# The first attention's weights, rotary tables and bias are loaded into a shared on-chip buffer during the GRU recurrence

**Profile.** How to read it: one execution, slowest core, us unless ns; L and a number is a source line. 1 busy time by engine, 2 the same in 40 slices (tenths; PEclk the granted TensorE clock), 3 DMA queues, 4 the chain that set the end, 5 groups by cost and what they waited for, 6 DMA issues and landing times. The chain is left out here.

```text
span 3256.7 us, 102195 instructions
## 1 busy us (share of the span) xinstructions
PE 2799.2 (86%) x39174; PEld 2131.6 (65%) x39174; DVE 1926.3 (59%) x7151; ACT 1349.7 (41%) x3564; POOL 727.6 (22%) x1669
## 2 busy tenths in 40 slices
PE   7999999999996769888447677777889899999997
PEld 3599999999994336665222222222679799999996
DVE  4377777777773145553626556666263377777774
ACT  3243443443442224444123455555422255555553
POOL 0022222222222430000111000000007144444442
PEclk9955555555556979999777888988689899999998
DMA  3000000000002546552284644462301289999986
GB/s 130 1 0 0 0 0 0 0 0 0 0 0 101 96 73 58 45 50 22 79 166 122 74 65 54 53 71 36 120 14 47 94 232 237 237 237 237 237 237 154
DMA packets 175498, 275.14 MB, mean 84 GB/s; under 512 B 19816, under 2 KB 101992, under 8 KB 173272
## 3 DMA queue, kind: packets, MB, share of 16 engines
q1 hardware_dynamic: 151224, 217.99, 30.5%
q0 software_dynamic: 23104, 49.36, 8.6%
q10 hardware_dynamic: 1056, 6.29, 0.5%
HBM read 207.56 MB, written 69.43 MB: 85 GB/s over the span
## 5 line engine op out<-in xcount | busy, mean ns | idle before, releaser
L1399 PE MATMUL e_gu<-x_hi,gu_hi 128*128 128x256 f32 x1512 | 430.1, 284 | 14.6 <-DVE d_lo L1630 7.2
L1399 PE MATMUL e_gu<-x_hi,gu_lo 128*128 128x256 f32 x1512 | 429.6, 284 | 0.0
L1399 PE MATMUL e_gu<-x_lo,gu_hi 128*128 128x256 f32 x1512 | 428.1, 283 | 0.0
L1244 DVE TENSOR_REDUCE neg_max<-c_s 128x1 f32<-128x512 f32 x512 | 319.7, 683 | 163.2 <-PE c_s L1310 162.9
L1178 ACT ACTIVATE probs<-c_t 128x512 f32<-128x512 f32 x512 | 273.4, 601 | 224.5 <-PE c_t L1319 224.5
L410 PE MATMUL ps_r<-h,w_lo 128*128 128x8 f16 x4096 | 332.4, 169 | 0.0
L414 PE MATMUL ps_n<-h,w_hi 128*128 128x16 f16 x4096 | 331.5, 174 | 0.0
L410 PE MATMUL ps_n<-h,w_lo 128*128 128x8 f16 x4096 | 326.7, 168 | 0.0
L1310 PE MATMUL c_s<-k_st,q_st 99*128 99x512 bf16 x512 | 210.3, 414 | 132.1 <-DMA k_st<-key_bias 91.0
L414 PE MATMUL ps_z<-h,w_hi 128*128 128x16 f16 x4096 | 317.9, 174 | 0.0
L414 PE MATMUL ps_r<-h,w_hi 128*128 128x16 f16 x4096 | 314.3, 174 | 0.0
(11 more groups left out here) (270 smaller groups left out, 7036.2 us busy)
## 6 DMA issues: line engine op xcount, KB each, us to landing
raw_gu<-w_gate_up SPq DMA_DIRECT2D x49, 1408.0 KB, 6.3
raw_d<-w_down SPq DMA_DIRECT2D x49, 512.0 KB, 7.2
q_st<-q_parts SPq DMA_DIRECT2D x96, 256.0 KB, 10.8
q_parts<-parts SPq DMA_DIRECT2D x32, 384.0 KB, 2.8
k_st<-k_parts SPq DMA_DIRECT2D x48, 256.0 KB
raw_d<-w_down SPq DMA_DIRECT2D x49, 192.0 KB, 7.2
v_pad<-v_sb SPq DMA_DIRECT2D x8, 1024.0 KB, 5.1
k_parts<-parts SPq DMA_DIRECT2D x20, 384.0 KB, 2.5
```

The source lines that it names most:

```text
L1244: nc.vector.tensor_reduce(neg_max[l % 2][:, i:i + 1], ps_s[RING[i]][:], AX_X, ALU.max, negate=True)\
L1399: mm = pe.matmul(into[0:rows, half * TILE:(half + 1) * TILE], a[:, k, off:off + rows], b[:, k, :], start=(k == 0 and n == 0), stop=(k == K ...
```

**Timings so far.**

| | us |
|---|---|
| median of 3 executions | 3247.59 |
| lowest, highest | 3240.77, 3255.87 |
| profiled execution, span from its first to its last instruction (the page gives no other time of it) | 3256.7 |
| PE busy in the profiled execution | 2799.2 (86%) |
| DVE busy | 1926.3 (59%) |
| ACT busy | 1349.7 (41%) |

**Reference program.**

```python
x = x + attn(gru(cond, x, W_ih, W_hh, b_ih, b_hh), Wq, Wk, Wv, Wo, b_out)  # x: 8 x 256 x 512, f32
x = x + ffn(cond2(x, cond, Wq2, Wk2, Wv2, b2), gate_w, w_gate_up, w_down, shared_gate_up, shared_down)
# gru: 256 steps; h_new = (1 - z) * n + z * h with gates from x W_ih + h W_hh
# attn: causal, 32 query heads on 8 key heads of 16, rotary tables; ctx @ Wo + b_out
# cond2: masked attention over the 256 channels, 16 heads, per batch
# ffn: 16 routed experts (top 4 of 2 of 4 groups) and 2 shared ones
```

**Patch.** The GRU's `w_stage` becomes a buffer `stage` that is opened once for the whole kernel. Once the last split of the raw weights is done, SyncE loads the first attention's four weights, two tables and bias into it, counted by a new semaphore `s_aw`. At the head of the first attention only `swap` is loaded ahead of `x1`; PE and DVE wait for those eight loads (128 counts), and DVE waits for `x1` (144) after the projections, where the bias is added to it. The issue of `x1` waits for the 128 counts. The second attention's weights, mask and probabilities and some buffers of the experts' phase are views of `stage` as well.

```diff
-def gru_phase(nc, seqT, xT, h0T, w_ih, w_hh, b_ih, b_hh):
+WALL = KC * D
+def attention_weights(stage):
+    w = Buffers()
+    w.wq, w.wo = (stage[:, i * WALL:(i + 1) * WALL].rearrange("p (k n) -> p k n", k=KC) for i in range(2))
+    at = 2 * WALL
+    w.wk, w.wv = (stage[:, at + i * KC * P:at + (i + 1) * KC * P].rearrange("p (k n) -> p k n", k=KC) for i in range(2))
+    at += 2 * KC * P
+    w.cos, w.sin = (stage[:, at + i * T:at + (i + 1) * T] for i in range(2))
+    at += 2 * T
+    w.bout = stage[:, at:at + D]
+    return w
+def gru_phase(nc, seqT, stage, xT, h0T, w_ih, w_hh, b_ih, b_hh, w_q, w_k, w_v, w_o, b_out, rope_cos, rope_sin, s_aw):
...
-        w_stage = sb("w_stage", [P, KC, GATES * D])
+        w_stage = stage[:, :].rearrange("p (k n) -> p k n", k=KC)
...
+            sp.wait_ge(s_prep, PREP + len(SPLITS))
+            w = attention_weights(stage)
+            for to, of in ((w.wq, w_q), (w.wk, w_k), (w.wv, w_v), (w.wo, w_o)):
+                sp.dma_start(to, of.rearrange("(k p) n -> p k n", p=P)).then_inc(s_aw, 16)
+            sp.dma_start(w.cos, rope_cos).then_inc(s_aw, 16)
+            sp.dma_start(w.sin, rope_sin).then_inc(s_aw, 16)
+            sp.dma_start(w.bout, b_out.partition_broadcast(P)).then_inc(s_aw, 16)
...
-def first_attention(nc, seqT, x1, x, w_q, w_k, w_v, w_o, b_out, rope_cos, rope_sin, rope_swap):
+def first_attention(nc, seqT, stage, s_aw, x1, x, rope_swap):
...
-            for to, of in ((wq, w_q), (wk, w_k), (wv, w_v), (wo, w_o)):
-                sp.dma_start(to[:], of.rearrange("(k p) n -> p k n", p=P)).then_inc(s_w, 16)
-            sp.dma_start(cos[:], rope_cos).then_inc(s_w, 16)
-            sp.dma_start(sin[:], rope_sin).then_inc(s_w, 16)
-            sp.dma_start(swap[:], rope_swap).then_inc(s_w, 16)
-            sp.dma_start(bout[:], b_out.partition_broadcast(P)).then_inc(s_w, 16)
+            sp.dma_start(swap[:], rope_swap).then_inc(s_aw, 16)
+            sp.wait_ge(s_aw, 128)
             sp.dma_start(x1[:, :].rearrange("p (i d) -> p i d", d=D),
-                         x.rearrange("b (i p) d -> p (b i) d", p=P)).then_inc(s_w, 16)
+                         x.rearrange("b (i p) d -> p (b i) d", p=P)).then_inc(s_aw, 16)
...
-            dve.wait_ge(s_w, 144)
+            dve.wait_ge(s_aw, 128)
...
             x1v = x1[:, :].rearrange("p (i d) -> p i d", d=D)
+            dve.wait_ge(s_aw, 144)
             nc.vector.tensor_tensor(x1v, x1v, bout[:, None, :].broadcast_to((P, B * QT, D)), ALU.add).then_inc(s_prep, 1)
...
-            pe.wait_ge(s_w, 144)
+            pe.wait_ge(s_aw, 128)
...
-        wq, wk, wv = (sb(n, [P, CC, C2]) for n in ("w2q", "w2k", "w2v"))
+        room = iter(stage[:, i * T2:(i + 1) * T2] for i in range(12))
+        wq, wk, wv = (next(room).rearrange("p (k n) -> p k n", k=CC) for _ in range(3))
...
-        mask = sb("mask", [P, T2])
+        mask = next(room)
...
-        probs = [sb(f"probs2{i}", [P, T2]) for i in range(8)]
+        probs = [next(room) for _ in range(8)]
...
-        s.raw_gu0, s.raw_d0 = sb("raw_gu0", [P, KC, 2 * I]), sb("raw_d0", [P, NCH, D])
+        s.raw_gu0 = stage[:, 0:KC * 2 * I].rearrange("p (k n) -> p k n", k=KC)
+        s.raw_d0 = stage[:, KC * 2 * I:KC * 2 * I + NCH * D].rearrange("p (k n) -> p k n", k=NCH)
+        s.last = stage[:, 6144 - 256:6144]
+        s.spare = [stage[:, KC * 2 * I + i * D:KC * 2 * I + (i + 1) * D] for i in range(NCH, NCH + 3)]
...
-        rows_sb = [sb(f"rows_sb{i}", [P, D]) for i in range(2)]
-        zeros = sb("zeros", [P, D])
+        rows_sb, zeros = s.spare[0:2], s.spare[2]
...
-        pair = sb("pair", [P, TOPK, TILES, 2], U32)
+        pair = s.last[:, 0:TOPK * TILES * 2].bitcast(U32).rearrange("p (k i o) -> p k i o", k=TOPK, i=TILES)
```

More of the change, by code:

```diff
@@ L216, in _ @@
         def _(act):
-            act.dma_start(w_stage[:], w_ih.rearrange("(k p) n -> p k n", p=P)).then_inc(s_w, 16)
+            act.dma_start(w_stage, w_ih.rearrange("(k p) n -> p k n", p=P)).then_inc(s_w, 16)
             def first_part(what):
@@ L230, in _ @@
             act.wait_ge(s_prep, PREP + GATES)
-            act.dma_start(w_stage[:], w_hh.rearrange("(k p) n -> p k n", p=P)).then_inc(s_w, 16)
+            act.dma_start(w_stage, w_hh.rearrange("(k p) n -> p k n", p=P)).then_inc(s_w, 16)
             for blk in range(NBLK):
@@ L476, in first_attention @@
         hs = seqT[:, :].rearrange("p (c n) -> p c n", c=KC)
-        wq, wo = (sb(n, [P, KC, D]) for n in ("wq", "wo"))
-        wk, wv = (sb(n, [P, KC, P]) for n in ("wk", "wv"))
+        w = attention_weights(stage)
+        wq, wo, wk, wv, cos, sin, bout = w.wq, w.wo, w.wk, w.wv, w.cos, w.sin, w.bout
         swap = sb("swap", [P, P])
         q_raw = [sb(f"q_raw{i}", [P, BLK]) for i in range(2)]
-        bout = sb("bout", [P, D])
-        cos, sin = sb("cos", [P, T]), sb("sin", [P, T])
         q_cos = [sb(f"q_cos{i}", [P, BLK]) for i in range(2)]
@@ L514, in first_attention @@
         ps_x = bank("a_x")
-        s_w, s_prep, s_id = sem("a_w"), sem("a_prep"), sem("a_id")
+        s_prep, s_id = sem("a_prep"), sem("a_id")
         s_proj, s_raw, s_swap, s_rope, s_rot = (sem("a_" + n) for n in ("proj", "raw", "swap", "rope", "rot"))
@@ L924, in _, with second_attention @@
             run_quads(pe, quad, first_max)
-def second_attention(nc, seqT, x1, cond, w_q, w_k, w_v, bias):
+def second_attention(nc, seqT, stage, x1, cond, w_q, w_k, w_v, bias):
     SCALE = HD ** -0.5
@@ L1411, in down, with experts @@
     return mm
-def experts(nc, seqT, x1, gate_wT, w_gate_up, w_down, out, indirect_sems):
+def experts(nc, seqT, stage, x1, gate_wT, w_gate_up, w_down, out, indirect_sems):
     x_rows = nc.dram_tensor("x_rows", [N + TILE, D], F32, kind="Internal").ap()
@@ L2081, in build @@
         seqT = ctx.enter_context(nc.sbuf_tensor("seqT", [P, KC * N], F32))
-        gru_phase(nc, seqT, xT, h0T, w_ih, w_hh, b_ih, b_hh)
+        stage = ctx.enter_context(nc.sbuf_tensor("w_stage", [P, KC * GATES * D], F32))
+        s_aw = ctx.enter_context(nc.semaphore("attention_weights"))
+        gru_phase(nc, seqT, stage, xT, h0T, w_ih, w_hh, b_ih, b_hh, a_wq, a_wk, a_wv, a_wo, a_bout, rope_cos, rope_sin, s_aw)
         x1 = ctx.enter_context(nc.sbuf_tensor("x1", [P, TILES * D], F32))
-        first_attention(nc, seqT, x1, x, a_wq, a_wk, a_wv, a_wo, a_bout, rope_cos, rope_sin, rope_swap)
-        second_attention(nc, seqT, x1, cond, c_wq, c_wk, c_wv, c_b)
-        experts(nc, seqT, x1, gate_wT, w_gate_up, w_down, out, indirect_sems)
+        first_attention(nc, seqT, stage, s_aw, x1, x, rope_swap)
+        second_attention(nc, seqT, stage, x1, cond, c_wq, c_wk, c_wv, c_b)
+        experts(nc, seqT, stage, x1, gate_wT, w_gate_up, w_down, out, indirect_sems)
 def rope_tables():
```

**Predicted.** The prediction took the kernel, ahead of the first attention's projections, to be bound by the load of x; 3247.6 - 17.4 = 3230.2 us, given as 3230 us with a range of 3219 to 3241.

**After the run.** Faster: a run takes 0.53% less time than it did.

The changed kernel takes 3233.09 us (median of six executions, 3230.01 to 3237.47) against 3250.97 us of the kernel before (median of six executions, among them the three given ahead of the prediction; 3240.77 to 3255.87). The ratio is 0.9947 with a 95% interval of 0.9931 to 0.9964. The medians differ by 17.9 us; by the interval the saving lies between 12 and 22 us.

A forecast was written before the change was run, and what follows sets the result against it.

The forecast's parts named there:

- the gain of the head reaches the end: All 20 projection rounds hang on PE's start and barriers separate later phases, so the whole 17.4 us gain should reach the end.
- PE idle until x, the last of nine loads, has landed: Between the GRU and the first attention's projections, PE sits idle 25.2 us in one wait that x's landing ends.
- GpSimd's set-up of constants: Next gate of the first projection: last memsets end near 1013.5 us, so PE starts there instead of 1030.95, 17.4 us earlier.
- The lone load left in front, `swap`: The projections wait for this 64 KB load alone in this phase; issued at about 1007.6 us, it lands before 1013.
- the end of x's load: Issued about 1011 us, x lands near 1028 after at most 17.3 us, just missing the first store of parts near 1030.
- The way to the other side: x delays the first stores and the parts pipeline stalls, giving back 17.4 us, about 3248 us; no separate chance given.
- ACT's 19.0 us wait for a store: ACT's long wait for a store, 19.0 us, stems from later loads and stays after the change.
- the early loads to cost nothing: Early loads run while PE multiplies from other buffers and no other load is under way, so little is added.
- the forecast saving: The first projection starts 17.4 us earlier, and the whole kernel saves that much.

**Why the prediction was right.**

The main cause of the measured outcome: the first projection of the first attention starts 17.6 us sooner after the recurrence, 5.8 us instead of 23.35 us after the first load of that phase is issued. The medians of the whole kernel differ by 17.9 us (3250.97 to 3233.09; ratio 0.9947, 0.9931 to 0.9964). In six profiles of the two kernels and their variants, what is left of the span without this head and without the score loop behind the projections agrees within 3.4 us, so the gain of the head reaches the end.

- The prediction said that the phase opens with PE idle until x, the last of nine loads, has landed. With x alone taken out of the loads that the first projection waits for, and the weights still loaded at the head of the phase, PE started 10.8 us sooner and the kernel took 11.5 us less. With the weights loaded early and x still waited for ahead of the first projection, PE started 7.5 us sooner and the kernel took about 10 us less (by its interval 8 to 17). So each half of the change gives a part. The two need not add up: with both, another wait ends last and sets the 17.6 us.
- It named that wait: GpSimd's set-up of constants, ending near 1013.5 us, 5.9 us after the first issue of the phase at 1007.6. The changed kernel shows PE released by GpSimd's last memset, at 1014.71 us, 5.8 us after its first issue at 1008.93. The lone load left in front, `swap`, was down near 1010.7 us, before the 1013 that the prediction asked of it.
- It put the end of x's load near 1028 us and the first store of parts near 1030, so that the two should just miss each other. They came at 1025.0 and 1030.20, so they missed each other by 5 us and not by 2: the duration taken for x was too long. x took 14.2 us here and 13.8 and 14.0 us in the two kernels with half of the change, where it is also issued only once the other loads are down, against 17.3 to 17.6 us in the three profiles that issue it behind eight loads. The rounds of projections took 145.7 us against 145.5, so nothing was given back. The way to the other side that the prediction named, the rounds stalling behind stores that x delays, did not come about. In no run did a store meet x's load, so the price that the prediction put on that is not shown.
- It expected ACT's 19.0 us wait for a store to stay, as it stems from later loads. It is 19.5 us after the change, and 19.0 to 19.7 us in all six profiles. In the kernel before it begins near 1110.6 us, while SyncE issues the loads of the next batch (1101.73 to 1114.72), and the next store is issued only behind them, at 1115.38; no run took these loads away.
- It expected the early loads to cost nothing. They were issued from 99.5 us on and were down near 111.3 us, 40 us ahead of the recurrence, so they ran beside the input products and not during the recurrence. PE was busy for all 13.00 us from 99 to 112 with and without them, and from the last splits of the weights to the first product of the recurrence all six profiles took 53.85 us, two of them with the early loads.
- The time itself came 3 us above the forecast 3230 us. The saving was 17.9 us instead of 17.4; the base was off, as the kernel before ran at a median of 3250.97 us over six executions and 3251.78 us over sixteen others, and not at the 3247.59 us of the first three. That the medians' difference agrees with the forecast saving to 0.5 us is partly luck, as its interval reaches from 12 to 22 us; that the start moved by 17.6 us where 17.4 was forecast is not.

What the two profiles alone would have told wrongly is the size: their spans differ by 26.0 us. Ten of these lie in the first attention's score loop, and they are not shown to be the change's: the kernel before took 377.2 us there in one profile and 364.9 in another, and with the new buffers but the old loads and waits the kernel took what it took before (ratio 1.0000, 0.9990 to 1.0010).

The Trainium skill says on "DMA: Bandwidth & Descriptors", under "Rules for kernel authors", to issue a DMA early, compute, and wait for it late. The traces agree for each half of it alone: issuing the weights early gave 7.5 us of start, and waiting late for x gave 10.8.

**What to carry to other kernels.**

When a phase opens with several loads behind one count, read which consumer needs which of them first. Here it was worth more to take the load that is needed last out of that wait (10.8 us, with two waits added and two counts lowered) than to load the others a phase earlier (7.5 us, with a buffer kept for them). The sum ends at the next wait, so read from the same trace what else the first instruction needs; here it was the set-up by GpSimd and DVE, done 5.8 us after the first load of the phase is issued. Before crediting a change with a stage that it does not touch, profile the same code twice.

**What the runs showed of the hardware that was not expected.**

PE was granted half its clock (0.50, that is 1.2 GHz) through the recurrence although it was busy for 96% of it (827.25 of 857.7 us in the kernel after), with products of 8 to 32 columns, and it had run at 1.00 (2.4 GHz) in the input products of 512 columns just before. The profile by windows of the kernel after (stretch, length, busy us of PE, PEld, DVE, ACT and POOL, PEclk, DMA share, GB/s) shows the fall as the steps begin near 151 us:

```profile
100.00:150.00 50.00, 49.98 (x232) 22.46 (x230) 14.43 (x20) 9.53 (x13) 0.00 (x0) 1.00 0.19 63
150.00:160.00 10.00, 8.77 (x300) 8.30 (x300) 6.21 (x42) 2.85 (x15) 2.09 (x12) 0.72 0.01 3
160.00:200.00 40.00, 38.84 (x1225) 36.22 (x1221) 28.33 (x216) 15.40 (x73) 8.90 (x48) 0.50 0.00 0
200.00:300.00 100.00, 96.59 (x3052) 90.57 (x3049) 70.91 (x538) 40.63 (x184) 22.23 (x120) 0.50 0.00 0
```

So the projections start at half clock whether PE's gap ahead of them is 25 us or 7.7 us. The same view of the first projections, after the change and before it:

```profile
1014.70:1018.00 3.30, 3.29 (x4) 1.52 (x5) 0.00 (x0) 0.00 (x0) 0.00 (x0) 0.50 0.98 361
1018.00:1022.00 4.00, 4.00 (x10) 1.71 (x9) 0.69 (x1) 0.59 (x1) 0.00 (x0) 1.00 1.05 399
```

```profile
1031.00:1034.00 3.00, 3.00 (x4) 1.44 (x5) 0.00 (x0) 0.00 (x0) 0.00 (x0) 0.50 0.00 0
1034.00:1038.00 4.00, 4.00 (x7) 1.58 (x6) 0.00 (x0) 0.48 (x1) 0.00 (x0) 0.68 0.00 0
```

In this pair the clock rises sooner after the shorter gap, but over all profiles that does not follow the gap. The first 16 products took 8.8 us after the 7.7 us gap of the changed kernel, 9.9 and 8.7 us after 25.2 us in the two profiles of the kernel before, and 8.6 us after 25.3 us with the new buffers and the old loads. They took 9.5 us after 14.4 us with x alone no longer waited for, and 9.7 us after 17.8 us with the weights alone loaded early.

The load of x ran at 361 to 399 GB/s beside the projections of the changed kernel, and the rounds took as long as before (145.7 and 145.5 us).

The score loop of the first attention differs by 16 us between profiles (361.3 to 377.2), 0.5% of the kernel and nearly as much as the change itself. Between the two profiles of the kernel before it differs by 12 us, and 5.0 us of these are PE's busy time for the same products and 6.9 us its waits for one load (`v_st`). What makes them differ from execution to execution was not settled.
